# Linear attention in an adaLN block: 64-row tiles for scores and values, Silu from its table, another stage order

## Chip, cores and metric

The kernel runs on all 8 cores of one Trainium2 chip. Each core does 2 of the 16 batch elements and works without the others. The time is the device time of the slowest core, in microseconds (us).

## What is computed

An adaLN block on x of shape (16, 512, 256), with 16 heads of 16 channels and chunks of 64 tokens. Per element:

```
mod = silu(c) @ Wmod                                  # six vectors of 256: shifts, scales, gates
h = layernorm(x) * (1 + ca) + sa
q, k, v = rmsnorm(h @ Wq), rmsnorm(h @ Wk), rmsnorm(h @ Wv);  g = h @ Wg
gt = log_sigmoid(h @ Wgt) / 16                        # one log decay per head and token
# per head and chunk of 64 tokens, bc = cumsum(gt) in the chunk:
o  = (q k^T * exp(bc_i - bc_j) * causal) v  +  (q * exp(bc)) S        # S: state before the chunk
S' = exp(bc_last) * S + (k * exp(bc_last - bc))^T v
x = x + ga * ((silu(g) * rmsnorm(o)) @ Wo)
h = layernorm(x) * (1 + cb) + sb
x = x + gb * sigmoid(xr @ Wr^T) * (relu(xk @ Wk^T)^2 @ Wv^T)          # xr, xk: mixes with the token before
```

## The kernel before

Each core has B = 2 elements e, of T = 512 tokens: 4 tiles t of 128 tokens or 8 chunks, and 256 channels in two halves of 8 heads. PSUM has eight banks, four to an element: `bank(e, n)`.

**The order.** `stage_order()` writes out one list of stages (name, perhaps a part; element). Each engine's block walks this list and issues what it has for each stage, so the list sets the order on every engine and on SyncE's DMA queue. Between engines only semaphores order the work; `wait_ge` stops an engine's whole queue.

**The opening** (to about 77 us). Layer norm, transposes, modulation (L874, L1180), then products with three kinds of weights split in a rounded part and a rest (`project_h`, L860): queries, keys, values, gate g. `second_modulation` computes four modulation columns in bank(1, 3) and `raw_gates` (L915) the two gate vectors there. Log decays are summed and split into bf16 parts (`decay_parts`, L1268). ScalarE fills `arg_rhs` (L637) with 16 operations, `arg_constants`, used as filler between other work. `value_copies` moves the values out of PSUM in a padded form; `key_decays`, `key_tails`, `key_tokens`, `scale_logs`, `key_scale` make the decayed keys `k_dec`; `chunk_products` and `chunk_states` make the states of all chunks, which are copied into block-diagonal form in `state_diags`.

**The loop** (about 77 to 109 us). A unit u is a half and a tile, 8 per element. For each unit and both elements, TensorE makes `exponents(u+1)` (bf16, the decay exponents in bank 2), `attend(u)` (values weighted by probabilities, and the states' part) and `scores(u+1)` (bank 0). ScalarE takes the exponential (L777), VectorE multiplies by the scores (L1386) to give the probabilities of the next unit.

In before, rows of a score tile are 64 tokens by parity of the head: `pair_rows(c, parity)` puts the two chunks' even and odd heads on swapped halves, so that a value product has K = 128 rows (both heads of a pair) and 32 output columns. `q_diag` holds the queries block-diagonally, 8 heads apart, for K = 128 in the scores; one half at a time: SyncE's queue places half 0 before the loop (L485) and half 1 in two steps in it (`scores`, L487). Zeros come from `zero_by_dma` (L455) on the same queue: v_pairs[1], q_diag[1] (after the last weights are rounded, as the staged weights lie there), state_diags (after the gates' product, as the modulation weights lie there).

Silu of g is made as g * exp(min(g, 0) - ln(1 + exp(-|g|))) in the loop: VectorE L1372 and L1379, ScalarE L758, L762, L766, GpSimd L605. So ScalarE needs one table set up to the sigmoid at the end (L798).

After the loop come the head norm (L1077), `attention_out` (L1094), the second layer norm and the feed-forward part.

## Time and profile before

| | us |
|---|---|
| median of 3 runs | 152.15 (151.24 to 152.35) |
| the profiled execution | 150.57 |
| its span, core 5 (cores 146.6 to 149.1) | 149.1 |
| TensorE busy | 122.7 (82%) |
| VectorE busy | 106.1 (71%) |
| ScalarE busy | 92.1 (62%) |
| GpSimd busy | 36.1 (24%) |

PE is TensorE's matmuls, PEld its weight loads, DVE VectorE, ACT ScalarE, POOL GpSimd, SPq the issuing of SyncE's DMAs. An fp32 matmul leaves two records, an fp32r or bf16 one leaves one. "idle <-" names what ended the idle time before an instruction. The granted clock is 1.00 at 2.4 GHz and 0.50 at 1.2 GHz.

### The profile page before, as it was taken

The page shows a single profiled execution, that of the slowest core. Times are in us where ns is not written, and L with a number is a line of the kernel's source. Part 1 is how long each engine was busy: PE and PEld are TensorE (multiplying, and loading weights), DVE is VectorE, ACT ScalarE, POOL GpSimd, SP SyncE. Part 2 cuts the span into 40 slices and gives each one's busy share as a digit, 9 for nine tenths or more (in the row PEclk, how much of TensorE's full clock was granted, in tenths as well). Part 3 has the DMA queues.
Part 4 walks back from the last instruction along what each step waited for, and adds up shares of the span by engine and source line. Part 5 has one row for each costly group of instructions (what it writes and reads, how often), then busy time and mean ns, then how long its engine had stood idle before and what let it go on. Part 6 is the DMA issues. An engine that isn't in the chain of part 4 may idle for free.

```text
span 149.1 us, 3764 instructions; the slowest of 8 cores (146.6 to 149.1 us)
## 1 busy us (share of the span) xinstructions
PE 122.7 (82%) x1239; PEld 86.1 (58%) x1239; DVE 106.1 (71%) x220; ACT 92.1 (62%) x183; POOL 36.1 (24%) x61
## 2 busy tenths in 40 slices
PE   0909979989995698975529999899989995999990
PEld 0209637776794676642226566565557752766980
DVE  5244686609999987699984279962635999799473
ACT  4936159899797856699360979974554143648500
POOL 6655100000000000048990039432000012020060
PEclk9999999999999659999855899999999999999998
DMA  1899983000395534920000201100036000000016
GB/s 23 195 300 313 288 295 145 4 2 0 103 298 162 97 61 139 302 71 2 0 4 9 56 14 28 47 2 4 0 74 217 0 0 0 4 0 0 0 58 225
DMA packets 11411, 13.21 MB, mean 89 GB/s; under 512 B 1952, under 2 KB 8192, under 8 KB 11392
## 3 DMA queue, kind: packets, MB, share of 16 engines
...
q8 instruction: 10, 0.16, 0.5%
...
## 4 chain that ended last, share of the span: by engine, by line
PE 45%; DMA 17%; DVE 13%; issue 9%; SPq 6%; ACT 6%; DVEq 1%; ACTq 0%
PE ps L1037 10%; PE ps L1090 7%; DMA q_diag<-chunk_decay 6%; DMA state_diags<-in_L_wmod 6%; DMA state_diags<-chunk_decay 5%; PE ps L1129 5%; PE ps L1057 4%; SPq L485 3%; PE ps L870 3%; PE ps L1101 2%; PE ps L1080 2%; SPq L509 2%; PE ps L1021 2%; PE ps L878 2%; DVE state_diags L412 2%
## 5 line engine op out<-in xcount | busy, mean ns | idle before, releaser
L1037 PE MATMUL ps<-q_diag,k_buf 128*64 128x256 f32 x128 | 19.1, 426 | 0.0
L1386 DVE TENSOR_TENSOR x_buf<-ps,x_buf 128x512 f32<-128x512 f32 x16 | 10.9, 688 | 7.7 <-PE ps L1037 7.3
L600 POOL TENSOR_TENSOR h_buf<-late,h_buf 128x512 f32<-128x512 f32 x2 | 3.0, 1511 | 50.1 <-ACT chunk_decay L741 50.1
L849 PE MATMUL ps<-chunk_keep 128*128 128x512 bf16 x35 | 11.5, 484 | 3.5 <-DVE chunk_keep L1166 3.5
L1057 PE MATMUL ps<-x_buf,v_pairs 128*32 128x64 f32 x256 | 8.7, 235 | 6.8 <-DVE x_buf L1386 3.5
L777 ACT ACTIVATE x_buf<-ps,kv_scale_log 128x256 f32<-128x256 f32 x32 | 12.5, 477 | 1.2 <-PE ps L1021 1.2
L1057 PEld LDWEIGHTS ps<-x_buf,v_pairs 128*32 128x32 f32 x256 | 5.6, 115 | 12.1 <-issue 12.1
L1037 PEld LDWEIGHTS ps<-q_diag,k_buf 128*64 128x64 f32 x128 | 8.7, 146 | 4.2 <-issue 1.1
L639 ACT ACTIVATE arg_rhs<-mask_rhs,head_bias 128x512 bf16<-128x512 bf16 x16 | 10.4, 712 | 0.0
L398 POOL TENSOR_TENSOR q_diag<-k_buf 128x512 f32<-128x512 f32 x2 | 2.7, 1326 | 27.6 <-ACT k_buf L804 27.6
L849 PEld LDWEIGHTS ps<-chunk_keep 128*128 128x128 bf16 x35 | 4.1, 122 | 8.3 <-issue 6.5
L1129 PE MATMUL ps<-q_diag,w_fk 128*128 128x512 f32 x16 | 7.3, 601 | 1.8 <-DVE q_diag L1430 1.8
L605 POOL TENSOR_TENSOR late<-late 128x512 f32<-128x512 f32 x4 | 5.0, 1281 | 13.7 <-ACT late L766 13.7
L878 PE MATMUL ps<-c_silu,state_diags 128*128 128x2 f32 x32 | 5.4, 299 | 3.5 <-DMA state_diags<-in_L_wmod 3.5
L878 PEld LDWEIGHTS ps<-c_silu,state_diags 128*128 128x128 f32 x32 | 5.4, 261 | 4.5 <-issue 4.4
L387 DVE COPY v_pairs<-ps 64x256 f32<-64x256 f32 x16 | 6.7, 422 | 0.5
L1430 DVE SCALAR_TENSOR_TENSOR q_diag<-q_diag,mu,k_buf 128x512 f32<-128x512 f32 x8 | 6.7, 891 | 0.4 <-DVE q_diag L398 0.4
L1021 PE MATMUL ps<-arg_rhs,arg_lhs 128*64 128x256 bf16 x64 | 5.8, 293 | 1.3 <-ACT h_buf L738 1.1
L1398 DVE TENSOR_TENSOR late<-late 128x512 f32<-128x512 f32 x4 | 2.8, 692 | 5.5 <-ACT late L789 5.5
L862 PE MATMUL ps<-h_hi,w_g 128*128 128x512 f32 x16 | 6.2, 521 | 0.0
L1021 PEld LDWEIGHTS ps<-arg_rhs,arg_lhs 128*64 128x64 bf16 x64 | 3.7, 117 | 4.3 <-issue 3.5
L1129 PEld LDWEIGHTS ps<-q_diag,w_fk 128*128 128x128 f32 x16 | 2.9, 189 | 5.5 <-issue 5.5
...
## 6 DMA issues: line engine op xcount, KB each, us to landing
...
```

Of the source, the lines that this page charges most:

```text
L387: copy(v_pairs[e][pair_rows(c, parity), c, tiles, :, parity * DH:(parity + 1) * DH], v[pair_rows(c, 0), :, :, parity, :]).then_inc(done, 1)
L639: a.activation(arg_rhs[:, h, :].rearrange("p (n c) -> p n c", c=CHUNK), mask_rhs[:].unsqueeze(1).to_broadcast([P, CHUNKS, CHUNK]), ACT.Ide ...
L777: a.activation(probs[e][:, u % 2, cols], bank(e, 2)[:, cols], ACT.Exp, scale=1.0 / GATE_NORM, bias=kv_scale_log[e][:, c, t:t + 1]).then_in ...
L849: mm(dst, chunk_keep[:, 0:P], chunk_keep[:], start=True, stop=True)
L878: last = mm(dst[:, m * B:(m + 1) * B], wmod_sb[:, k, first_col + m * P:first_col + (m + 1) * P], c_silu[:, k, :], start=(k == 0), stop=(k ...
L1021: last = mm(pair_scores(e, 2, c, parity), arg_lhs[e][:, cols], arg_rhs[:, half * HPH + parity:(half + 1) * HPH:2, cols], start=True, stop= ...
L1037: last = mm(pair_scores(e, 0, c, parity), kT[e][:, half, cols], q_diag[e][:, parity::2, cols], start=True, stop=True)
L1057: last = mm(heads_of(e, half)[32 * q:32 * q + 32, cols], v_pairs[e][:, c, t, half * PAIRS + q, :], probs[e][:, u % 2, first:first + CHUNK] ...
L1090: last = mm(place(e, t), lhs[:, t * P:(t + 1) * P], w, start=begin, stop=end)
L1129: last = mm(bank(e, half), w_fk[:, k, half * P:(half + 1) * P], xkT[e][:, k, :], start=(k == 0), stop=(k == HALVES - 1))
L1386: v.tensor_tensor(part, bank(e, 0), part, ALU.mult).then_inc(probs_ready[e], 1)
L1430: v.scalar_tensor_tensor(out=(xrT, xkT)[which][e][:, half, :], in0=shift_d[e][:, half, :], scalar=mu[:, which, half:half + 1], in1=h2T[e][ ...
```

## The change

- **Scores.** `q_diag` becomes `q_masked` [P, halves, 4, T]: four heads apart in a row group of 64. A score product has K = 64 and 64 outputs: four per unit (chunk c, row group r), row group r writing to bank r, columns 0 to 255. Both halves are placed at once, per element, by 8 DMAs of 64 KB (16 for both); the placements in the loop go.
- **Probabilities** have rows by token (both chunks of a tile in their own order), so the exponents are two products of 512 columns for four of 256, and one ScalarE operation for two; `kv_scale_log` needs one small operation for four and `k_dec` one for three.
- **Values.** v_pairs [P, tiles, pairs, 3, 16] keeps a zero block between the two heads; 8 copies of full height replace 16 of half height. A value product has K = 64 and 32 outputs: 16 per unit for 8. The 8 (7 at first) state products stay. The chunk products are 64 per element for 32, of 32 columns for 64, into banks 0 and 1.
- **Places.** Heads of both halves lie in the right halves of banks 0 and 1, so attend(4) waits for heads_out(0), and attention_out for heads_out(1). head_squares is bank 3 for both halves.
- **Silu** is ScalarE's own function, read from PSUM in `gates`. It needs another table set: `silu_table` after decay_logits(1), `exp_table` after gates(1). The Silu stages of the loop go.
- **Zeros.** ScalarE zeroes both v_pairs (1536 columns each) in place of v_pairs[0] and q_diag[0]; the queue zeroes q_masked[0] at the start in place of v_pairs[1], and q_masked[1] and state_diags as before; the latter at stage raw_gates.
- **Order.** second_modulation, raw_gates and the gate products move behind the values and query sums; key_decays, key_tails and key_tokens behind those; gate_copies behind key_tokens(1); decay_sums (SyncE's six small DMAs) behind raw_gates.

```diff
@@ -56,29 +56,29 @@
 
     order = [("norm1_stats", 0), ("norm1", 0), *rhs(0, 1, 2), ("first_modulation", 0), ("norm1_stats", 1),
              ("logit_weights", 0), ("modulate1", 0), (("round_weights", 0), 0), ("norm1", 1), ("decay_logits", 0),
-             ("modulate1", 1), (("round_weights", 1), 0), ("queries", 0), ("decay_logits", 1), *rhs(3),
-             ("queries", 1), ("second_modulation", 0), (("round_weights", 3), 0), *rhs(4, 5)]
-    order += both(*parts("decay_parts", range(2))) + [(("round_weights", 2), 0)] + both("raw_gates")
-    order += rhs(6, 7) + both(*parts("decay_parts", range(2, 7)), "decay_sums")
-    order += [("keys", 0), *rhs(8, 9), ("keys", 1), *rhs(10, 11, 12), ("head_constants", 0), ("gate_signed", 0),
-              ("query_sums", 0), ("query_sums", 1), ("values", 0), *rhs(13, 14, 15), ("values", 1)]
-    order += [("key_decays", 0), (("value_copies", 0), 0),
-                             (("value_copies", 1), 0), (("value_copies", 0), 1), ("key_tails", 0),
-                             (("value_copies", 1), 1), ("gate_copies", 1), ("key_tokens", 0), ("scale_logs", 0), ("key_scale", 0),
-                             ("gate_products", 0), ("gates", 0), ("key_decays", 1),
-                             ("key_tails", 1), ("key_tokens", 1), ("scale_logs", 1), ("key_scale", 1),
-                             ("gates", 1), ("gate_products", 1)]
-    order += [("decay_products", 0), ("chunk_products", 0),
-              ("decay_products", 1), (("exponents", 0), 0), ("chunk_products", 1), (("exponents", 0), 1),
-              (("chunk_states", 0), 0), (("scores", 0), 0), (("scores", 0), 1), ("query_decays", 0),
-              (("chunk_states", 1), 0), (("chunk_states", 0), 1), (("chunk_states", 2), 0), (("probs", 0), 0),
-              (("chunk_states", 1), 1), ("query_decays", 1), (("probs", 0), 1), (("chunk_states", 2), 1)]
+             ("modulate1", 1), (("round_weights", 1), 0), ("queries", 0), ("decay_logits", 1), ("silu_table", 0),
+             *rhs(3), ("queries", 1), (("round_weights", 3), 0)]
+    order += both(*parts("decay_parts", range(2))) + [(("round_weights", 2), 0)] + rhs(4, 5)
+    order += [("keys", 0), *rhs(6), ("keys", 1), *rhs(7, 8)]
+    order += both(*parts("decay_parts", range(2, 7)))
+    order += [("head_constants", 0), ("values", 0), (("value_copies", 0), 0), (("value_copies", 1), 0), *rhs(9, 10),
+              ("values", 1), (("value_copies", 0), 1), (("value_copies", 1), 1), *rhs(11, 12), ("query_sums", 0),
+              ("query_sums", 1), ("second_modulation", 0), ("raw_gates", 0), ("gate_products", 0), *rhs(13, 14, 15),
+              ("gate_products", 1), ("gate_signed", 0), ("gates", 0), ("key_decays", 0), ("gates", 1),
+              ("exp_table", 0), ("key_tails", 0)]
+    order += both("decay_sums")
+    order += [("key_tokens", 0), ("key_decays", 1), ("key_tails", 1), ("scale_logs", 0), ("key_scale", 0), ("decay_products", 0),
+              ("chunk_products", 0), ("key_tokens", 1), ("gate_copies", 1), (("chunk_states", 0), 0),
+              ("scale_logs", 1), ("key_scale", 1), ("query_decays", 0), (("chunk_states", 1), 0),
+              ("decay_products", 1), ("chunk_products", 1), (("exponents", 0), 0), (("chunk_states", 2), 0),
+              (("chunk_states", 0), 1), (("scores", 0), 0), (("exponents", 0), 1), ("query_decays", 1),
+              (("probs", 0), 0), (("chunk_states", 1), 1), (("scores", 0), 1), (("chunk_states", 2), 1),
+              (("probs", 0), 1)]
 
 
     units = 8
-    between = {0: ["gated_outputs", ("silu_size", 0), ("silu_exp", 0)], 1: [("silu_log", 0)], 2: [("silu_gate", 0), ("silu_size", 1)],
-               3: [("heads_out", 0), "query_eps", ("silu_exp", 1)], 4: [("silu_log", 1)],
-               5: [("silu_gate", 1), ("head_eps", 0), ("head_norm", 0)], 6: [("head_eps", 1)], 7: [("heads_out", 1)]}
+    between = {0: ["gated_outputs"], 3: [("heads_out", 0), "query_eps"],
+               5: [("head_eps", 0), ("head_norm", 0)], 6: [("head_eps", 1)], 7: [("heads_out", 1)]}
...
-        LAST_TILES = (1, 3)
+        def chunk_rows(c):
+
+            return slice(CHUNK * c, CHUNK * (c + 1))
+
+        SCORE_COLS = BANK // 2
+
+        def scores_of(e):
+
+            return banks(e, 0)[:, :, 0:SCORE_COLS]
+
+        def heads_of(e):
+
+            return banks(e, 0)[:, :, SCORE_COLS:BANK].rearrange("p c (t n) -> p t c n", t=TILES)
+
+        def by_tile(t):
+
+            return t.rearrange("p (t c n) -> p t c n", t=TILES, c=2)
+
+        def head_squares(e):
...
+            for parity in range(2):
+                copy(v_pairs[e][:, tiles, :, 2 * parity, :], v[:, :, :, parity, :]).then_inc(done, 1)
...
+            zero_by_dma(q_flat[0], q_zeroed[0])
...
+            def raw_gates(e):
+                if e == 0:
 
                     sp.wait_ge(mod_product, 2)
                     sp.wait_ge(gate_product, 1)
...
                 if e == B - 1:
-                    for n in range(B):
-                        sp.wait_ge(q_zeroed[n], 16 if n else 1)
-                        sp.wait_ge(qT_ready[n], 1)
-                    place_queries(0, slice(0, T))
-
-            def place_queries(half, cols):
+                    sp.wait_ge(w_rest, 4)
+                    zero_by_dma(q_flat[1], q_zeroed[1])
+                sp.wait_ge(q_zeroed[e], 16)
+                sp.wait_ge(qT_ready[e], 1)
                 for h in range(HPH):
                     rows = slice(DH * h, DH * (h + 1))
-                    sp.dma_start(q_diag_both[rows, :, h, cols], late_both[rows, :, 2, half, cols]).then_inc(q_placed, 16)
...
+                    sp.dma_start(q_masked[e][rows, :, h % GROUP, :], qT[e][rows]).then_inc(q_placed[e], 16)
...
+            for e in range(B):
+                a.activation(v_pairs[e][:].rearrange("p t a s d -> p (t a s d)"),
+                             zero[:].to_broadcast([P, 3 * TILES * HEADS // 2 * DH]), ACT.Copy).then_inc(v_zeroed[e], 1)
+
+            def silu_table(_):
+                a.preload_act_table_set("silu_and_others")
+
+            def exp_table(_):
+                a.preload_act_table_set("natural_log_exp_and_others")
...
-                a.activation(g_copy[e], banks(e, 2), ACT.Copy).then_inc(gcopy_ready[e], 1)
+                a.activation(g_copy[e], banks(e, 2), ACT.Silu).then_inc(gcopy_ready[e], 1)
...
-                for c in range(2):
-                    cols = slice(c * UNIT // 2, (c + 1) * UNIT // 2)
-                    a.activation(probs[e][:, u % 2, cols], bank(e, 2)[:, cols], ACT.Exp, scale=1.0 / GATE_NORM,
-                                 bias=kv_scale_log[e][:, c, t:t + 1]).then_inc(decay_ready[e], 1)
+                a.activation(probs[e][:, u % 2, :], bank(e, 2), ACT.Exp, scale=1.0 / GATE_NORM,
+                             bias=kv_scale_log[e][:, t:t + 1]).then_inc(decay_ready[e], 1)
...
             def second_modulation(_):
                 pe.wait_ge(wmod2_loaded, 16)
+                pe.wait_ge(kT_ready[1], 2)
                 mod_columns(bank(1, 3), 3 * D)
...
-                pe.wait_ge(kvsq_ready[e], TILES)
-                pe.wait_ge(vpad_ready[e], len(PAIR_PLACES))
+                pe.wait_ge(kvsq_ready[e], 2)
+                pe.wait_ge(vpad_ready[e], 2)
...
-                pe.wait_ge(vpad_ready[e], 2 * len(PAIR_PLACES))
+                pe.wait_ge(kvsq_ready[e], TILES)
+                pe.wait_ge(vpad_ready[e], 4)
...
                     pe.wait_ge(kT_ready[e], half + 1)
+                    if e:
+                        pe.wait_ge(gate_step, 1)
                     project_h(e, bank(e, 2 + half), w_g, half)
...
+                        n = half * TILES + t
                         for q in range(PAIRS):
-                            n = half * CHUNKS + 2 * t
-                            last = mm(bank(e, 1)[32 * q:32 * q + 32, n * 32:(n + 2) * 32],
-                                      k_dec[e][:, t, half * P + 32 * q:half * P + 32 * q + 32],
-                                      v_pairs[e][:, :, t, half * PAIRS + q, :],
-                                      start=True, stop=True)
+                            for c in range(2):
+                                last = mm(bank(e, c)[32 * q:32 * q + 32, n * 32:(n + 1) * 32],
+                                          k_dec[e][chunk_rows(c), t, half * P + 32 * q:half * P + 32 * q + 32],
+                                          v_pairs[e][chunk_rows(c), t, half * PAIRS + q, 0::2, :],
+                                          start=True, stop=True)
...
-                for c, parity in PAIR_PLACES:
+                    pe.wait_ge(decay_ready[e], u)
+                for c in range(2):
                     cols = chunk_cols(t, c)
-                    last = mm(pair_scores(e, 2, c, parity), arg_lhs[e][:, cols],
-                              arg_rhs[:, half * HPH + parity:(half + 1) * HPH:2, cols], start=True, stop=True)
+                    last = mm(bank(e, 2)[chunk_rows(c), :].rearrange("p (h n) -> p h n", h=HPH), arg_lhs[e][:, cols],
+                              arg_rhs[:, half * HPH:(half + 1) * HPH, cols], start=True, stop=True)
...
-                    last = mm(pair_scores(e, 0, c, parity), kT[e][:, half, cols],
-                              q_diag[e][:, parity::2, cols], start=True, stop=True)
+                    for r in range(2):
+                        last = mm(bank(e, r)[chunk_rows(c), 0:SCORE_COLS].rearrange("p (h n) -> p h n", h=GROUP),
+                                  kT[e][chunk_rows(r), half, cols], q_masked[e][chunk_rows(r), half, :, cols],
+                                  start=True, stop=True)
...
                     pe.wait_ge(pool_step[e], 1)
+                    pe.wait_ge(ohalf_ready[e], 1)
...
+                for parity in range(2):
+                    for q in range(PAIRS):
+                        head = 2 * q + parity
+                        for c in range(2):
+                            last = mm(place(q, c),
+                                      v_pairs[e][chunk_rows(c), t, half * PAIRS + q].rearrange("p s d -> p (s d)")[
+                                          :, parity * DH:parity * DH + 2 * DH],
+                                      probs[e][chunk_rows(c), u % 2, head * CHUNK:(head + 1) * CHUNK],
+                                      start=(parity == 0), stop=(parity == 1 and t + c == 0))
...
+                        last = mm(place(q, c), state_diag[e][:, half, n - 1, 32 * q:32 * q + 32],
+                                  q_dec[e][half][:, chunk_cols(t, c)], start=False, stop=True)
...
                 pe.wait_ge(gated_ready[e], 1)
                 if k == 0:
-                    pe.wait_ge(probs_ready[e], 2 * TILES)
+                    pe.wait_ge(ohalf_ready[e], 2)
...
-                for c, parity in PAIR_PLACES:
-                    v.tensor_scalar(kv_scale_log[e][pair_rows(c, parity), c, :], kv_log[e][pair_rows(c, 0), :], -0.5, None,
-                                    ALU.mult).then_inc(prep_step[e], 1)
+                v.tensor_scalar(kv_scale_log[e][:], kv_log[e][:], -0.5, None, ALU.mult).then_inc(prep_step[e], 1)
...
+                v.tensor_tensor(k_dec[e].rearrange("p t (h d) -> p (t h) d", d=DH),
+                                banks(e, 0).rearrange("p b (h d) -> p (b h) d", d=DH),
+                                k_tail[e][:].unsqueeze(2).to_broadcast([P, TILES * HEADS, DH]),
+                                ALU.mult).then_inc(kdec_ready[e], 1)
...
+                    for c in range(2):
+                        v.tensor_tensor(
+                            kv_new[e].rearrange("p a e (t c) -> p c a t e", c=2)[:, c],
+                            bank(e, c)[:, 0:CHUNKS * 32].rearrange("p (a t e) -> p a t e", a=HALVES, t=TILES),
+                            head_block[:].unsqueeze(1).unsqueeze(1).to_broadcast([P, HALVES, TILES, 32]),
+                            ALU.mult).then_inc(state_step[e], 1)
```

## Rows read from the trace of the kernel before

**Rows 1.** The page: busy time of the engines, and VectorE's product of the probabilities

```profile
PE 122.7 (82%) x1239; PEld 86.1 (58%) x1239; DVE 106.1 (71%) x220; ACT 92.1 (62%) x183; POOL 36.1 (24%) x61
...
L1386 DVE TENSOR_TENSOR x_buf<-ps,x_buf 128x512 f32<-128x512 f32 x16 | 10.9, 688 | 7.7 <-PE ps L1037 7.3
```

**Rows 2.** The chain of waits in order of time: start us, us, what

```profile
38.56 8.68 DMA q_diag<-chunk_decay
...
56.78 8.17 DMA state_diags<-chunk_decay
...
77.34 0.66 PE ps L1057 x16
...
85.33 0.44 PE ps L1021 x8
...
87.37 0.25 PE ps L1057 x8
87.62 0.11 PE ps L1060 x8
...
87.95 1.01 PE ps L1037 x8
88.97 0.44 PE ps L1021 x8
...
108.82 0.61 ACT late L782
```

**Rows 3.** The timeline of SyncE's queue, 20 to 110 us

```profile
47.36 5.14 SPq L485 DMA_DIRECT2D q_diag<-late  x8
```

**Rows 4.** Windows: TensorE's busy us (instructions), granted clock, DMA share, GB/s

```profile
49.50:56.00 6.50, 5.75 (x18) 0.50 0.44 78
...
73.50:83.00 9.50, 6.16 (x82) 0.50 0.05 11
83.50:109.00 25.50, 24.90 (x542) 1.00 0.08 19
```

**Rows 5.** The timeline of TensorE, 22 to 50 us: start, us, line, idle before

```profile
33.02 1.96 PE L922 MATMUL ps<-state_diags,k_buf 128*128 128x512 f32 x4 [0.59 <-DVE mod_cols L1184]
...
46.21 0.40 PE L942 MATMUL ps<-w_v,h_lo 128*128 128x256 f32 x2
48.44 0.20 PE L958 MATMUL ps<-head_sel_neg,split 128*64 128x16 bf16 x2 [1.83 <-DVE v_pairs L387]
```

**Rows 6.** The timeline of TensorE, 50 to 78 us

```profile
58.21 0.63 PE L971 MATMUL ps<-ident,k_buf 128*128 128x128 f32 x4 [0.42 <-ACT k_tail L708]
...
62.03 1.10 PE L998 MATMUL ps<-v_pairs,x_buf 128*32 128x64 f32 x64
```

**Rows 7.** The timeline of VectorE, 22 to 80 us

```profile
33.76 0.69 DVE L1226 TENSOR_TENSOR w_v<-q_diag,w_v 128x512 fp32r<-128x512 f32 x1 [0.99 <-ACT w_v L657]
...
46.52 7.21 DVE L387 COPY v_pairs<-ps 64x256 f32<-64x256 f32 x16
...
61.78 2.13 DVE L1329 TENSOR_TENSOR x_buf<-ps,k_tail 128x512 f32<-128x512 f32 x3 [0.24 <-DVE k_tail L1320]
...
65.50 2.28 DVE L1354 TENSOR_TENSOR_SCAN state<-chunk_decay,late 128x512 f32<-128x512 f32 x1
...
71.57 1.57 DVE L1354 TENSOR_TENSOR_SCAN state<-chunk_decay,late 128x512 f32<-128x512 f32 x1
73.07 1.69 DVE L1339 TENSOR_TENSOR late<-late,h_buf 128x512 f32<-128x512 f32 x1
```

**Rows 8.** The timeline of ScalarE, 0 to 22 us

```profile
1.06 1.28 ACT L626 ACT_TABLE_LOAD   x1 [1.06 <-PEq L1481]
3.32 0.21 ACT L628 ACTIVATE c_tmp<-cT_sb 128x4 f32<-128x4 f32 x1 [0.98 <-DMA cT_sb<-in_L_c]
```

**Rows 9.** The timeline of ScalarE, 22 to 80 us

```profile
49.95 1.28 ACT L686 ACTIVATE gate<-gate 64x512 f32<-64x512 f32 x2
...
59.57 0.20 ACT L714 ACTIVATION_READ_ACCUMULATOR h_buf<-ps 128x1 f32 x1
```

174 lines of the change are left out of this document (43 added, 131 removed).

## The prediction

> **What bounds the kernel now.** I read the page first, then the chain of waits, then the timelines of TensorE, ScalarE and VectorE between 22 and 78 us, then windows with the granted clock. TensorE is busy 82% of the span [rows 1], but that is an average over two stages with different limits. The chain [rows 2] shows them. From 38.56 us it is not a compute engine that sets the end, but SyncE's queue: the 2 MB zeroing of q_diag[1] (8.68), eight query placements (5.14, [rows 3]), six rows for arg_rhs, then the zeroing of state_diags (8.17), which ends at 65.0, where ScalarE goes on. From there VectorE carries it: its timeline [rows 7] has the k_dec of element 1 at 61.78 and hardly a gap until the last state copies end at 77.2, and TensorE waits for it. The loop proper begins with attend(0) of element 1 at 77.34 and ends with the square at 108.82: 31.5 us in which TensorE alone sets the time. Its clock was at the lower level (1.2 GHz, 0.50) from about 73.5 to 83 and at 2.4 GHz after that [rows 4], so some 3 us of the loop is paid to the clock.
>
> **The loop.** One pair of units (both elements) takes 85.33 to 88.97, 3.64 us: exponents 0.44 for both, and twice attend 0.58 (87.37 to 87.95) and scores 1.02 [rows 2]. A score product is 128 rows deep and 64 wide, so four of them go in two column tiles as two waves: 0.16 to get going and 0.86 of streaming. With 64-row tiles the four products fall on four separate quarters and two banks. If they run together, one wave of 0.43 remains: 0.59, a gain of 0.43. The other way is that row tiles take turns: products (c0,r0), then (c0,r1) with (c1,r0), then (c1,r1), three waves, 1.45, a loss of 0.43. The trace has no tile of fewer than 128 rows, so this is unknown; the nearest rows are column tiles, and these plainly overlap (8 records of attend in 0.11). I take one wave. The Trainium skill (TensorE: Matmul & The Clock Gate, Part 3) says that tiles in different row groups run concurrently too; no row here shows it.
>
> Attend gets 16 value products in place of 8, on eight tiles in place of four. Together they stream 0.22 as now; if they only keep the present pace of 8 records per 0.11, they take 0.44. I take 0.22, as each tile has the same work as now. But the tile shape now changes once more inside attend (64x32 for values, 128x32 for states), and a change of shape shows as 0.25 for the first group against 0.11: +0.14. Exponents are two products of 512 columns for four of 256, which is the same. Net gain 0.43 - 0.14 = 0.29 per element and unit, 15.5 of them after the loop begins: **-4.5**. (Bounds: -6.7 without the extra switch; +12 if row tiles take turns in both, 0.43 + 0.14 + 0.22 each.)
>
> One wait is new in it. The heads of half 0 and half 1 now share one place, so attend(4) waits for heads_out(0). VectorE's queue has probs(4) of element 1 (0.69, [rows 1]) and then heads_out of element 0 (0.69) ahead of that; TensorE has only 0.44 of exponents to do after the last scores. With 0.2 to start and 0.1 to return: 1.7 - 0.5 = **+1.2**, once. Bounds 0 and 1.9, if element 1 is held as well.
>
> The Silu steps leave the loop (ScalarE 12, VectorE 8, GpSimd 4 operations), and ScalarE's exponents become one operation for two. In the loop they lay beside TensorE, which sat idle there for under 0.2 us after 83.5: worth 0. The second-half query placements (16 DMAs) lay beside it too: 0. After the loop attention_out waits for heads_out(1) instead of the probabilities; head_norm on TensorE takes longer than that: 0.
>
> **The opening.** Here the order changes most, and here a cost appears. I walk the new order with durations of before.
>
> 1. silu_table puts a table load of 1.28 [rows 8] on ScalarE after decay_logits(1), ahead of w_v. VectorE was waiting for w_v (0.99, [rows 7]), so its whole queue shifts by 1.28.
> 2. VectorE began the value copies at 46.52 [rows 7]. Three operations before it move behind (two for gates, two sums: 2.4 in all), +1.28: 45.4. Copies are 8 for 16, full height at the same duration, 0.45 from start to start (7.21 for 16): 3.6, until 49.0. The query sums (1.2) come next, and only then second_modulation: ready at 50.4.
> 3. TensorE no longer has the modulation and the gates' product between queries and keys (30.6 to 34.4; the gates' product began at 33.02, [rows 5]), so the values end at 42.0 instead of 46.6, and the modulation product at 43.9. raw_gates needs mod_ready and waits until **50.4**: 6.5 us idle. Everything behind it on that queue waits: both gate products, key_decays, key_tokens.
> 4. In before, a pause of 1.83 [rows 5] preceded a fall to 1.2 GHz at about 49.3, and the clock was up again by 56.5 [rows 4], some 6 us after work came back. I expect the same: raw_gates takes 3.4 instead of 1.7 (its row has 1.96 with the fill), until 53.8; the gate products (1.4 a half at full clock, 12 passes of 512 columns) end at 57.9 and 60.7 instead of 56.8 and 61.5. Of that, 1.7 + 1.3 = 3.0 is the clock. So far nothing is lost in sum. But in before key_decays(0), key_tokens(0) and key_decays(1) were done ahead or in between; now they all stand behind the gates, because Silu and Exp need different tables.
> 5. Silu of element 1 until 61.75, exp_table 1.28 until 63.05, key_tails 0.22, transposes and squares (58.21 to 59.77 before, [rows 6, 9]) until 64.95, key_tails(1) 0.2. From the squares' end to k_dec was 2.0 (59.77 to 61.78); three small VectorE operations fewer make it 1.5: k_dec(0) at 66.65. One operation for three: 1.2 instead of 2.13, until 67.9.
> 6. chunk_products(0) 1.1 [rows 6] (twice the calls, half the columns, twice the tiles; bounds 0.6 and 2.2), then key_tokens(1) on TensorE, held by it: 1.3, squares 0.93: 71.3. ScalarE then has gate_copies in its way, 1.28 and 0.63 [rows 9], which lay in idle time before: 73.2. Then 1.5 and 1.2 again: k_dec(1) done at **75.9**, against 63.9.
> 7. What follows on VectorE took 64.9 to 77.34 in before, 12.4, with GpSimd at work beside it (a scan of 2.28 and one of 1.57, a query decay of 1.69 where its twin takes 0.69, [rows 7]). Without that it is about 10.6. GpSimd's work is moved along, not removed; I take 11.5. The loop begins at 87.4 instead of 77.34: **+10.1**.
>
> SyncE's queue is not what is late any more. It zeroes q_masked[0] early, places element 0's queries at about 30 to 35, zeroes q_masked[1] from 39.9 to 48.6 (VectorE's w_g is 1.3 later), places 8 more until 53.7 and zeroes state_diags as soon as raw_gates is done, until about 62. decay_sums is queued behind this and behind the last three arg_constants (56.8), and lands by 63. All that is before 75.9 and costs 0; with the gates out of the way it would be the bound.
>
> A table load's own row says 1.28. What comes behind one is hidden here: the first load ends at 2.34, and the next operation at 3.32 waited for a DMA [rows 8], so at most 0.98 more. I take 0. The Trainium skill (ScalarE: Activation LUTs, What ACT_TABLE_LOAD costs) has about 1.38 of drain in addition for every switch. By the row the two loads cost 2.6, by that page 5.3, an estimate from its figures.
>
> **The sum.** +10.1 - 4.5 + 1.2 = +6.8. The profiled execution took 150.57 (span 149.1), so 157.4 for such an execution. The median of the runs, 152.15, lies 1.6 above it: **159.0**. The likeliest case's own range is 155 to 162: 10.6 to 12.4 for VectorE (1 each way), the clock in step 4 (3 less if it stays at 2.4 GHz), loop bounds.
>
> **Rivals.**
> - *The gates do not hold the keys (faster).* One mechanism: second_modulation's wait in step 3. If VectorE gets to it so early enough that TensorE does not pause, 6.5 us of idle and 3.0 of half clock fall away, less 0.3 for the modulation itself: 9.2. The opening is 0.9 late and the sum is -2.4; with VectorE unhindered -3.3: 148.9 to 149.8. For it: the value copies are the larger part of what stands ahead, and a full-height copy with another stride has no row of its own. Against it: every one of its operations ahead of the modulation is a measured row. It decides from the point where the opening is under 3.3 us late; for 1% of gain under 1.8. Chance 0.12.
> - *In part (no change).* TensorE keeps 2.4 GHz and half of the pause goes: +6.8 - 3 - 3.2 = +0.6, 152.8. Chance 0.10.
> - *Tables cost more (slower).* 0.98 behind each load, both on the path: +2.0, 161.0. Chance 0.13. The drain that the Trainium skill (ScalarE: Activation LUTs) states would be of this kind.
> - *Row tiles take turns (slower still).* The loop is 12.2 longer instead of 4.5 shorter: 175.7. For it: nothing in the trace excludes it. Against: column tiles overlap fully. Chance 0.05.
> - Forecast: 0.60.
>
> **Numbers.** About 1% is what a measurement of this kernel can tell from no change. Faster by over 1% 0.12, within 1% 0.10, slower 0.78. The range leaves out the case of turn-taking tiles, most of the fastest, and the ends of the others: 151.5 to 164.0.
>
> **What would show it.** TensorE idle for some 6 us before the gates' product (now L922), ended by VectorE's mod_cols, and the lower clock after it; the first k_dec near 66.6 and the second near 75; the first attend of element 1 near 87; scores at about 0.6 for four products, a pair at 3.06 or so; one idle piece of about 1.2 before attend(4); no chunk_decay or placement DMA on the chain after 56 us. I am wrong in the opening if the modulation comes through early or if ScalarE slips the key tails ahead of the table; wrong in the loop if scores stay at 1.0; wrong altogether if the loop begins before 80.

## The result, and the profile after

| | before | after |
|---|---|---|
| executions | 149.9 to 152.4 | 160.97 and 161.01; eight more, 165.5 to 167.8 |
| ratio, with its 95% interval | | 1.066 (1.056 to 1.077), from the two |
| median of all | 151.65 | 166.57 |
| span of the core in the account below (core 5 in both) | 149.1 | 159.0 |

The change makes the kernel slower by some 10 us. In eight of the ten executions two to four of the cores were held at a lower granted clock and took longer, so the ratio is made from the two without such cores. The profiled execution is one of the eight: its cores 2, 3, 6 and 7 have 0.81 wherever the others have 1.00, from about 56 us on. So the loop is read from core 5, which has 1.00 there. The opening is read from core 3, the page's own; its row at 0.81 from 55.9 to 63.3 us stands with the windows below, and where it matters core 5 stands beside it.

The page after, its engines, and the spans of the two cores; they answer to [rows 1]:

```profile
PE 131.3 (80%) x1591; PEld 86.0 (52%) x1591; DVE 94.2 (57%) x196; ACT 83.5 (51%) x157; POOL 30.6 (19%) x57
```

```profile
core 3: 165.0 us, clock 0.810
...
core 5: 159.0 us, clock 0.851
```

GpSimd, VectorE and ScalarE all have less to do than before (30.6, 94.2 and 83.5 us for 36.1, 106.1 and 92.1), and yet the time grew. TensorE's busy time rose from 122.7 to 131.3 us, on a core whose clock is lower, and its share went from 82% to 80%. Less work was not less time: what grew are the waits ahead of the loop.

TensorE of core 3, 40 to 92 us (start, us, line, idle before); it answers to [rows 5, 6]:

```profile
41.38 1.84 PE L848 MATMUL ps<-c_silu,state_diags 128*128 128x2 f32 x16
49.37 3.75 PE L893 MATMUL ps<-state_diags,gate 128*128 128x512 f32 x4 [6.14 <-DVE mod_cols L1156]
...
61.90 0.72 PE L940 MATMUL ps<-ident,k_buf 128*128 128x128 f32 x4 [1.73 <-ACT k_tail L691]
...
66.53 1.54 PE L970 MATMUL ps<-v_pairs,x_buf 64*32 64x32 f32 x128 [2.73 <-DVE x_buf L1295]
68.06 1.94 PE L940 MATMUL ps<-ident,k_buf 128*128 128x128 f32 x8
...
76.05 1.54 PE L970 MATMUL ps<-v_pairs,x_buf 64*32 64x32 f32 x128 [5.43 <-DVE x_buf L1295]
...
89.23 0.50 PE L1028 MATMUL ps<-x_buf,v_pairs 64*32 64x64 f32 x32 [2.03 <-DVE x_buf L1334]
```

The modulation's product ends at 43.2, TensorE stands still for 6.14, and then the gates' product takes 3.75 for 1.96. Two more pauses, 2.73 and 5.43, are those for the decayed keys of each element. The first attend of element 1 starts at 89.23 (88.01 on core 5), where before it was 77.34 [rows 2].

VectorE of the same core, answering to [rows 7]:

```profile
44.91 2.74 DVE L389 COPY v_pairs<-ps 128x256 f32<-128x256 f32 x8
...
48.89 0.23 DVE L1156 TENSOR_SCALAR mod_cols<-ps 128x4 f32<-128x4 f32 x2
...
65.16 1.23 DVE L1295 TENSOR_TENSOR x_buf<-ps,k_tail 128x1024 f32<-128x1024 f32 x1 [0.24 <-DVE k_tail L1290]
...
74.68 1.22 DVE L1295 TENSOR_TENSOR x_buf<-ps,k_tail 128x1024 f32<-128x1024 f32 x1 [0.24 <-DVE k_tail L1290]
...
76.42 2.30 DVE L1320 TENSOR_TENSOR_SCAN state<-chunk_decay,late 128x512 f32<-128x512 f32 x1
78.89 2.88 DVE L413 COPY state_diags<-state 32x448 f32<-32x448 f32 x2 [0.17 <-DVE state L1320]
...
83.97 1.69 DVE L1320 TENSOR_TENSOR_SCAN state<-chunk_decay,late 128x512 f32<-128x512 f32 x1
85.83 2.21 DVE L413 COPY state_diags<-state 32x448 f32<-32x448 f32 x2 [0.17 <-DVE state L1320]
```

Here is what TensorE waited for: value copies (L389) until 47.65, two query sums (L1225), and only then mod_cols at 48.89. And here is what the loop waits for: the second k_dec (L1295) ends at 75.90, and VectorE's queue is full from there until 89.

ScalarE of the same core, answering to [rows 8, 9]:

```profile
60.24 1.28 ACT L618 ACT_TABLE_LOAD   x1
61.53 0.22 ACT L691 ACTIVATE k_tail<-ps 128x64 f32<-128x64 f32 x1
...
70.97 1.28 ACT L669 ACTIVATE gate<-gate 64x512 f32<-64x512 f32 x2
72.34 0.63 ACT L671 ACTIVATE gate<-gate 64x512 f32<-64x512 f32 x1
```

k_tail starts 1.29 after the start of the second table load. gate_copies stand at 70.97 to 72.97, between the squares and the scale of element 1.

SyncE's queue of the same core, answering to [rows 3]; the last line is decay_sums:

```profile
48.19 5.00 SPq L480 DMA_DIRECT2D q_masked<-late  x8
...
55.77 6.35 SPq L494 DMA_DIRECT2D arg_rhs<-split  x6
```

The loop on core 5, one pair of units at 2.4 GHz and the one pause; it answers to the loop's part of [rows 2]:

```profile
95.09 0.62 PE L988 MATMUL ps<-arg_rhs,arg_lhs 128*64 128x512 bf16 x4
95.65 0.46 PE L1028 MATMUL ps<-x_buf,v_pairs 64*32 64x64 f32 x32
96.03 0.43 PE L1036 MATMUL ps<-late,state_diags 128*32 128x64 f32 x16
96.39 0.66 PE L1003 MATMUL ps<-q_masked,k_buf 64*64 64x256 f32 x8
...
98.33 0.62 PE L988 MATMUL ps<-arg_rhs,arg_lhs 128*64 128x512 bf16 x4
...
103.20 0.46 PE L1028 MATMUL ps<-x_buf,v_pairs 64*32 64x64 f32 x32 [1.02 <-DVE late L1340]
```

Windows of core 5 after (the columns as in [rows 4], with the other engines' busy time ahead of the granted clock, DMA share and GB/s):

```profile
88.00:94.50 6.50, 6.49 (x156) 3.15 (x156) 1.78 (x3) 1.38 (x3) 2.52 (x3) 0.50 0.01 3
94.50:118.00 23.50, 22.36 (x685) 11.93 (x682) 11.53 (x18) 11.70 (x20) 0.00 (x0) 1.00 0.01 3
140.00:159.00 19.00, 15.36 (x87) 12.34 (x85) 12.39 (x20) 6.47 (x10) 3.28 (x3) 0.83 0.17 57
```

The lower clock lasts until 94.5 here, as it did until 83.5 before [rows 4]: 6.5 us of the loop for 6.2. In the last 19 us the granted clock is 0.83. The same core of before, in its last 19 us:

```profile
130.00:149.00 19.00, 15.16 (x93) 12.17 (x91) 13.20 (x21) 7.10 (x12) 3.59 (x3) 0.98 0.16 56
```

And core 3 after, in the opening and in the loop, as an instance of the four cores with 0.81 in place of 1.00:

```profile
55.90:63.30 7.40, 5.67 (x55) 4.07 (x53) 0.18 (x1) 4.87 (x11) 0.00 (x0) 0.81 0.73 210
...
94.50:118.00 23.50, 22.57 (x596) 10.95 (x588) 10.89 (x17) 10.87 (x18) 0.00 (x0) 0.81 0.01 3
```

### The profile page after: what moved, and what is told of

Read it like the earlier page. It is cut to its first block, busy times and chain, and to the rows that moved or that the text cites. A ratio compares the mean times of both kernels' runs of the same rounds, so it can differ in the third digit from the quotient of the medians.

```text
span 165.0 us, 4351 instructions; the slowest of 8 cores (159.0 to 165.0 us)
## 1 busy us (share of the span) xinstructions
PE 131.3 (80%) x1591; PEld 86.0 (52%) x1591; DVE 94.2 (57%) x196; ACT 83.5 (51%) x157; POOL 30.6 (19%) x57
## 3 DMA queue, kind: packets, MB, share of 16 engines
q1 hardware_dynamic: 11520, 14.02, 30.4%
## 4 chain that ended last, share of the span: by engine, by line
PE 55%; DVE 16%; issue 14%; ACT 6%; DMA 5%; DVEq 1%; SPq 1%; ACTq 0%
PE ps L1062 8%; PE ps L1003 6%; PE ps L832 5%; PE ps L1101 5%; DMA state_diags<-in_L_wmod 5%; PE ps L1073 4%; PE ps L1028 4%; PE ps L1036 4%; PE ps L1052 3%; PE ps L988 3%; PE ps L840 3%; PE ps L893 2%; PE ps L848 2%; DVE state_diags L413 2%; PE ps L970 2%
## 5 line engine op out<-in xcount | busy, mean ns | idle before, releaser
L1334 DVE TENSOR_TENSOR x_buf<-ps,x_buf 128x512 f32<-128x512 f32 x16 | 11.0, 690 | 12.9 <-PE ps L1003 12.7
L1003 PE MATMUL ps<-q_masked,k_buf 64*64 64x256 f32 x128 | 13.7, 508 | 3.1 <-DVE late L1311 3.1
L744 ACT ACTIVATE x_buf<-ps,kv_scale_log 128x512 f32<-128x512 f32 x16 | 10.2, 683 | 11.7 <-PE ps L988 11.6
L1028 PEld LDWEIGHTS ps<-x_buf,v_pairs 64*32 64x32 f32 x512 | 5.4, 121 | 11.5 <-issue 11.4
L622 ACT ACTIVATE arg_rhs<-mask_rhs,head_bias 128x512 bf16<-128x512 bf16 x16 | 10.8, 736 | 0.0
L1028 PE MATMUL ps<-x_buf,v_pairs 64*32 64x64 f32 x512 | 8.3, 249 | 3.0 <-DVE x_buf L1334 2.0
L1101 PE MATMUL ps<-q_masked,w_fk 128*128 128x512 f32 x16 | 8.8, 704 | 1.0 <-DVE q_masked L1377 1.0
L893 PE MATMUL ps<-state_diags,gate 128*128 128x512 f32 x4 | 3.8, 1094 | 6.1 <-DVE mod_cols L1156 6.1
L988 PE MATMUL ps<-arg_rhs,arg_lhs 128*64 128x512 bf16 x32 | 7.0, 515 | 0.1
L1377 DVE SCALAR_TENSOR_TENSOR q_masked<-q_masked,mu,k_buf 128x512 f32<-128x512 f32 x8 | 6.7, 891 | 0.4 <-DVE q_masked L399 0.4
L1003 PEld LDWEIGHTS ps<-q_masked,k_buf 64*64 64x64 f32 x128 | 4.0, 159 | 5.6 <-issue 4.3
L734 ACT ACTIVATE state_diags<-state 32x224 f32<-32x224 f32 x8 | 4.4, 597 | 3.9 <-DVE state L1320 3.9
```

What stands on the lines that cost most here:

```text
L622: a.activation(arg_rhs[:, h, :].rearrange("p (n c) -> p n c", c=CHUNK), mask_rhs[:].unsqueeze(1).to_broadcast([P, CHUNKS, CHUNK]), ACT.Ide ...
L744: a.activation(probs[e][:, u % 2, :], bank(e, 2), ACT.Exp, scale=1.0 / GATE_NORM, bias=kv_scale_log[e][:, t:t + 1]).then_inc(decay_ready[e ...
L988: last = mm(bank(e, 2)[chunk_rows(c), :].rearrange("p (h n) -> p h n", h=HPH), arg_lhs[e][:, cols], arg_rhs[:, half * HPH:(half + 1) * HPH ...
L1003: last = mm(bank(e, r)[chunk_rows(c), 0:SCORE_COLS].rearrange("p (h n) -> p h n", h=GROUP), kT[e][chunk_rows(r), half, cols], q_masked[e][ ...
L1028: last = mm(place(q, c), v_pairs[e][chunk_rows(c), t, half * PAIRS + q].rearrange("p s d -> p (s d)")[:, parity * DH:parity * DH + 2 * DH] ...
L1101: last = mm(bank(e, half), w_fk[:, k, half * P:(half + 1) * P], xkT[e][:, k, :], start=(k == 0), stop=(k == HALVES - 1))
```

## The account by cores

The mean over the cores tells more than the slowest one, since the cores of before differ by up to 3.6 us at one place, and those of other runs by up to 5.6. Each number is a mean of the times at which the cores reach a place in one profiled execution; cores at 0.81 from the opening on are left out (four cores of after and of the run gatecopies, two of again). "Last attend" is the start of its last product. With such a scatter a difference of means under 1 us says little; where a stretch within one core answers the question, it is given in the text.

| | k_dec(1) ends | first attend of element 1 | last attend | end |
|---|---|---|---|---|
| before | 61.5 | 75.7 | 107.0 | 148.1 |
| after | 75.2 | 88.6 | 117.8 | 159.6 |
| again | 74.9 | 88.3 | 117.6 | 157.9 |
| fill | 72.7 | 86.1 | 115.2 | 157.0 |
| gatecopies | 72.7 | 86.1 | 114.4 | 155.1 |
| tables | 77.0 | 90.3 | 119.2 | 160.3 |
| modearly | 68.8 | 82.2 | 111.0 | 151.8 |
| both | 68.2 | 81.5 | 110.3 | 150.8 |
| nosilu | 61.1 | 75.0 | 105.5 | 145.7 |
| tiles | 57.8 | 74.4 | 104.8 | 145.2 |
| tiles_again | 57.6 | 74.0 | 104.7 | 145.1 |
| tiles_narrow | 58.4 | 74.7 | 105.2 | 145.7 |

From before to after, by means: the opening +12.9, the loop -2.0, what follows it +0.6.

## Experiments

Theory 1 is the prediction's: the 64-row tiles gain by themselves, and the loss lies in the opening, in second_modulation's wait, the clock behind it, the tables and gate_copies. The rival theory 2 is in each expectation.

### The tiles alone

Order of the stages and the Silu by logarithms stay as in before; scores, values, exponents, states and key products are those of the change.

```diff
 # against after
-             ("modulate1", 1), (("round_weights", 1), 0), ("queries", 0), ("decay_logits", 1), ("silu_table", 0),
-             *rhs(3), ("queries", 1), (("round_weights", 3), 0)]
+             ("modulate1", 1), (("round_weights", 1), 0), ("queries", 0), ("decay_logits", 1), *rhs(3),
+             ("queries", 1), ("second_modulation", 0), (("round_weights", 3), 0), *rhs(4, 5)]
...
-                a.activation(g_copy[e], banks(e, 2), ACT.Silu).then_inc(gcopy_ready[e], 1)
+                a.activation(g_copy[e], banks(e, 2), ACT.Copy).then_inc(gcopy_ready[e], 1)
...
-    between = {0: ["gated_outputs"], 3: [("heads_out", 0), "query_eps"],
+    between = {0: ["gated_outputs", ("silu_size", 0), ("silu_exp", 0)], 1: [("silu_log", 0)], 2: [("silu_gate", 0), ("silu_size", 1)],
```

> The 64-row tiles, the probabilities by token rows and the places that go with them, alone: stage order and Silu by logarithms are those of before, no table load is added, and queries are placed per element before the loop. Theory 1 (the order with its gates and tables is what costs, the tiles gain): a pair of units 3.24 us instead of 3.64, 1.0 lost at attend(4), so about 2 us faster than before, 1 to 3 more if the opening follows SyncE's queue, which zeroes state_diags some 4 us earlier: 146.5 to 149.5 us. Theory 2 (the tiles themselves cost, by a lower granted clock or by row tiles that take turns): 153 us or more, with the loop no shorter than 31 us.

Measured: 149.53 (149.20 to 155.51), ratio 0.987 (0.980 to 0.994). Theory 1: this half of the change gains, by 2 us, and beats both kernels. It was taken again in more rounds, with a twin:

```diff
-                for c in range(2):
-                    last = mm(bank(e, 2)[chunk_rows(c), :]..., arg_rhs[:, half * HPH:(half + 1) * HPH, cols], ...)
+                for part in range(2):
+                    for c in range(2):
+                        heads = slice(part * HPH // 2, (part + 1) * HPH // 2)   # 256 columns a product
```

> The kernel that kept the stage order and the Silu by logarithms of before and took only the 64-row tiles took 149.53 against 151.07 for before, in 3 rounds. Taken again in 5 rounds beside its twin with narrow exponents. Theory 1 (the loop is shorter by 0.4 a pair of units): 0.98 to 0.99 of before again, interval below 1. Theory 2 (the gain was the luck of a few executions): within 0.5% of before.

> As tiles_again, with the exponents as four products of 256 columns for two of 512. In the loop of before, exponents take 0.54 from their start to the next group's start and the scores ahead of them 0.92 instead of 1.02; in the changed kernels 0.55 and 0.60. Theory 1 (two wide products and four narrow ones cost the same, and the part of a pair's gain that is missing lies in the scores ahead of the exponents and in attend): pair 3.24 and the time of tiles_again within 0.3 us. Theory 2 (wide products are dearer, by 0.12 a pair): pair 3.12, the time 0.9 us below tiles_again.

Measured: 149.30, 0.989 (0.984 to 0.995), and the twin 149.18, 0.989 (0.984 to 0.994). The gain of about 1% holds, with intervals below 1. Wide and narrow exponents cost the same (theory 1). TensorE of core 1, tiles and then its twin: exponents of a pair, and the wait at attend(4) in the first:

```profile
86.27 0.62 PE L1011 MATMUL ps<-arg_rhs,arg_lhs 128*64 128x512 bf16 x4
88.53 0.46 PE L1051 MATMUL ps<-x_buf,v_pairs 64*32 64x64 f32 x32 [1.63 <-DVE late L1381]
```

```profile
86.47 0.63 PE L1012 MATMUL ps<-arg_rhs,arg_lhs 128*64 128x256 bf16 x8
```

The k_dec of element 1 is done 3.7 earlier than in before (57.8 for 61.5), thanks to one operation for three and eight copies for sixteen, and yet the loop begins only 1.3 earlier. The chain of waits of tiles (core 3) says why:

```profile
37.95 8.69 DMA q_masked<-chunk_decay
...
59.99 3.05 DMA arg_rhs<-split
```

This is SyncE's queue again, as in before: the zeroing of q_masked[1], 16 query transfers, and behind them decay_sums, which lands at 63.04. That this queue bounds it is read from the chain and was not tried by moving it. In the loop this kernel waits 1.63 to 1.84 at attend(4) against 1.02 in after, and its loop is 30.4 long for 28.8 in modearly, where the Silu steps are gone. A part of that is the clock: on cores 0, 3, 4 and 5 the granted clock is 0.50 once more behind this wait (core 0: from 91.9 to 95.3), and their loops take 31.1 to 31.4, those of the four others 29.3 to 29.6.

### The modulation back between queries and keys

```diff
-             *rhs(3), ("queries", 1), (("round_weights", 3), 0)]
-    order += both(*parts("decay_parts", range(2))) + [(("round_weights", 2), 0)] + rhs(4, 5)
+             *rhs(3), ("queries", 1), ("second_modulation", 0), (("round_weights", 3), 0)]
+    order += both(*parts("decay_parts", range(2))) + [(("round_weights", 2), 0), ("raw_gates", 0)] + rhs(4, 5)
...
-              ("query_sums", 1), ("second_modulation", 0), ("raw_gates", 0), ("gate_products", 0), *rhs(13, 14, 15),
+              ("query_sums", 1), ("gate_products", 0), *rhs(13, 14, 15),
```

TensorE's waits that go with these places move with them.

> The changed kernel with second_modulation and raw_gates back between queries and keys, on all engines. Theory 1 (TensorE stands 6 to 7 us before the gates' product for VectorE's mod_cols, and all keys behind it): the pause goes, key_tails(0) comes 6.4 us earlier, the loop as well, about 155 us (153 to 156.5). Theory 2 (the wait only shows where time would be lost anyway, at the tables, the zeroing or the value copies): 159 us or more.

Measured: 154.88, ratio 1.022 (1.015 to 1.030), so theory 1. TensorE of core 4:

```profile
32.68 3.15 PE L892 MATMUL ps<-state_diags,gate 128*128 128x512 f32 x4 [0.59 <-DVE mod_cols L1156]
...
70.19 1.54 PE L970 MATMUL ps<-v_pairs,x_buf 64*32 64x32 f32 x128 [5.60 <-DVE x_buf L1295]
```

The pause ahead of the gates' product is 0.59, as in before [rows 5] (its 3.15 is the clock, at 0.50 on this core from 33.3 on), and k_dec(1) comes 6.4 earlier than in after (75.2 to 68.8). That is the price of the two stages' place, the clock included. What is left of the loss against tiles is 5.4 us; by the means the loop begins 7.8 later than in tiles, and being shorter gives 1.6 back. What differs in the opening are the keys behind the gate products and the two tables. The loads' rows are 2.6 together; how the rest divides was not tried, so that it is the order of the keys is argued and not shown.

With gate_copies moved too (the edit of gatecopies, below):

> As modearly, and gate_copies on ScalarE directly behind gates(0) instead of behind key_tokens(1). Theory 1 (both lie on the one chain to the second k_dec): 1.9 us less than modearly, about 153 us. Theory 2 (ScalarE is not what is late there): the same as modearly within 0.5 us.

Measured: 155.09, 1.023 (1.016 to 1.031), so theory 2: by the means k_dec(1) is 0.7 earlier (68.8 to 68.2), and in the time nothing of it can be seen. ScalarE of core 4, modearly and then both, shows why:

```profile
51.57 1.01 ACT L713 ACTIVATE late<-ps 128x1024 f32<-128x1024 f32 x1
53.39 1.02 ACT L713 ACTIVATE late<-ps 128x1024 f32<-128x1024 f32 x1 [0.81 <-PE ps L832]
```

```profile
48.23 1.01 ACT L713 ACTIVATE late<-ps 128x1024 f32<-128x1024 f32 x1
...
51.29 1.02 ACT L713 ACTIVATE late<-ps 128x1024 f32<-128x1024 f32 x1
```

Between the two Silu only 0.81 is idle, and gate_copies needs some 2.0: the second Silu now starts 3.06 behind the first for 1.82, so 1.2 of the 1.9 is paid there. From the start of k_dec(0) to the end of k_dec(1) a core takes 8.7 to 8.9 for 10.7 to 10.9.

### The clock: work in the pause

```diff
-              ("query_sums", 1), ("second_modulation", 0), ("raw_gates", 0), ("gate_products", 0), *rhs(13, 14, 15),
+              ("query_sums", 1), ("second_modulation", 0), (("keep_clock", 26), 0), ("raw_gates", 0), ("gate_products", 0), *rhs(13, 14, 15),
...
-                keep_clock(count, bank(1, 2))
+                if count == 26:
+                    pe.wait_ge(kT_ready[0], 2)
+                    keep_clock(count, bank(0, 2))
+                else:
+                    keep_clock(count, bank(1, 2))
```

> The changed kernel with 26 idle products of 512 columns (5.6 us) on TensorE in the pause before raw_gates; their result is not used. Theory 1 (the pause costs its length and then the lower clock): granted clock 1.00 in the gates' products, which end 2.4 us sooner, about 159 us. Theory 2 (the clock there costs nothing on the path, or the fillers bring the clock down elsewhere): within 0.5 us or slower.

Measured: 159.74 and 160.54, ratio 1.060 (1.051 to 1.069). TensorE of core 5, first after, then fill with its 26 idle products:

```profile
47.58 3.75 PE L893 MATMUL ps<-state_diags,gate 128*128 128x512 f32 x4 [6.14 <-DVE mod_cols L1156]
```

```profile
41.53 5.77 PE L819 MATMUL ps<-chunk_keep 128*128 128x512 bf16 x26
47.81 1.96 PE L893 MATMUL ps<-state_diags,gate 128*128 128x512 f32 x4 [0.51 <-DVE mod_cols L1160]
```

mod_cols is as late as in after (47.81 for 47.58), so nothing but the clock differs. The gates' product takes 1.96 for 3.75, and from its start to k_tail on ScalarE core 5 takes 9.99 for 12.83: the clock's price in this place is 2.8 on the core of the sum, and 1.8 to 2.8 on the four cores of after without 0.81 (all of fill take 10.0). At k_dec(1) it is 2.5 by the means (75.2 to 72.7). The whole time fell by 0.8, which the interval does not tell from nothing.

### gate_copies out of ScalarE's way

```diff
-              ("gate_products", 1), ("gate_signed", 0), ("gates", 0), ("key_decays", 0), ("gates", 1),
+              ("gate_products", 1), ("gate_signed", 0), ("gates", 0), ("gate_copies", 1), ("key_decays", 0), ("gates", 1),
...
-              ("chunk_products", 0), ("key_tokens", 1), ("gate_copies", 1), (("chunk_states", 0), 0),
+              ("chunk_products", 0), ("key_tokens", 1), (("chunk_states", 0), 0),
```

> The changed kernel with gate_copies (ScalarE, 1.9 us) directly behind gates(0), where ScalarE waits for the second gate product. Theory 1 (it lies on the chain to the second k_dec): 1.9 us less than the changed kernel. Theory 2 (something else is as late): within 0.5 us of it.

> The changed kernel as it is, for a reference on the same chip as the next three. Both theories: 161 to 162 us.

Measured: 164.43 (164.19 to 165.15) against 166.49 (161.59 to 168.47) for after again. Both profiles have cores at 0.81, and these medians can't be compared: a gain in the time is not shown. ScalarE of core 0: gate_copies lie between the two Silu now (from 57.07 on), and the scale of element 1's keys starts at 70.94 without them:

```profile
70.94 0.30 ACT L703 ACTIVATE kv_sumsq<-kv_sumsq,eps_rms 128x8 f32<-128x8 f32 x1
```

From the start of k_dec(0) to the end of k_dec(1) every core takes 8.8 for 10.7 to 10.8, so the 1.9 of gate_copies was on the path there, which is theory 1 for the place. The second Silu comes 0.3 later for it, since ScalarE waited there anyway. By the means k_dec(1) is done at 72.7 for 74.9, and the end is at 155.1 for 157.9.

### Two more table loads

```diff
             def exp_table(_):
                 a.preload_act_table_set("natural_log_exp_and_others")
+                a.preload_act_table_set("silu_and_others")
+                a.preload_act_table_set("natural_log_exp_and_others")
```

> The changed kernel with two more table loads behind exp_table. Theory 1 (a load costs its row, 1.28 us, all of it on the path here): 2.6 us more. Theory 2 (about 1.4 us of drain besides for every load): 5.3 us more. Theory 3 (not on the path): 0.

Measured: 169.08 (163.88 to 170.48). The medians can't be compared here either. ScalarE of core 1:

```profile
59.51 1.28 ACT L618 ACT_TABLE_LOAD   x1
60.80 1.28 ACT L619 ACT_TABLE_LOAD   x1
62.09 1.28 ACT L620 ACT_TABLE_LOAD   x1
63.38 0.22 ACT L693 ACTIVATE k_tail<-ps 128x64 f32<-128x64 f32 x1
```

Three loads and the first operation behind them: 1.28 each, and nothing between. From the end of the second Silu to k_tail every core takes 3.9 for 1.3 in after, so 2.6 for two loads of 2.56 by their rows, and all of it is on the path: by the means k_dec(1) is 1.8 later than in after, though the gates' product is 0.8 earlier there (47.6 for 48.4). Theory 1: a load costs its row. The Trainium skill (ScalarE: Activation LUTs, What ACT_TABLE_LOAD costs) has about 1.38 of drain beside it; by that two loads would have cost 5.3, an estimate from its figures, and this case's traces don't agree with that.

### Before without its Silu steps

```diff
-    between = {0: ["gated_outputs", ("silu_size", 0), ("silu_exp", 0)], 1: [("silu_log", 0)], 2: [("silu_gate", 0), ("silu_size", 1)],
-               3: [("heads_out", 0), "query_eps", ("silu_exp", 1)], 4: [("silu_log", 1)],
-               5: [("silu_gate", 1), ("head_eps", 0), ("head_norm", 0)], 6: [("head_eps", 1)], 7: [("heads_out", 1)]}
+    between = {0: ["gated_outputs"], 3: [("heads_out", 0), "query_eps"],
+               5: [("head_eps", 0), ("head_norm", 0)], 6: [("head_eps", 1)], 7: [("heads_out", 1)]}
...
-                dve.wait_ge(pool_step[e], half + 2)
-                v.tensor_tensor(g_copy[e][:, half], heads_of(e, half), g_log[e][:, half],
+                v.tensor_tensor(g_copy[e][:, half], heads_of(e, half), g_copy[e][:, half],
```

> The kernel before with its Silu left out: the 24 operations of the loop on ScalarE, VectorE and GpSimd go, and the heads are multiplied by g itself. Theory 1 (they lay beside TensorE, worth 0): within 0.5 us of before. Theory 2 (they hold the probabilities back or slow VectorE through GpSimd): 1.5 to 3 us faster.

Measured: 149.95, ratio 0.986 (0.976 to 0.995), so 2 us and not nothing. In before, TensorE of core 1 waits twice in the loop for the probabilities:

```profile
90.53 0.43 PE L1057 MATMUL ps<-x_buf,v_pairs 128*32 128x64 f32 x16 [0.32 <-DVE x_buf L1386]
...
94.68 0.32 PE L1057 MATMUL ps<-x_buf,v_pairs 128*32 128x64 f32 x8 [0.68 <-DVE x_buf L1386]
```

The order puts silu_size and silu_log of both elements ahead of them on VectorE. In nosilu no such wait is left on that core, and the mean loop is 30.5 for 31.3. These 0.8 are what the edit shows. The rest of the 2 us lies elsewhere: 0.9 behind the loop (40.2 for 41.1), where six of before's eight cores were at 0.81 in the last 17 us and two of nosilu's, and 0.7 ahead of it, of which 0.5 is there already at the gates' product (30.5 for 31.1), before any Silu step. Those parts can't be laid to the edit.

## Why the prediction was right, and where it was not

**The verdict and the side.** 159.0 was forecast, and the two executions of the ratio took 161.0: slower, and the pause and the order it names are there. The median of all ten, 166.57, lies above the range, for the level of 0.81, which the forecast did not have. The account below is core 5's, on which the sum was made; its span was to be 149.1 + 6.8 = 155.9 and was 159.0.

| | forecast | core 5 |
|---|---|---|
| start of the loop, element 1 | +10.1 | 88.01 - 77.34 = +10.7 |
| first attend to the head norm | -4.5 + 1.2 = -3.3 | 29.75 - 32.22 = -2.5 |
| head norm to the end | 0 | 41.2 - 39.5 = +1.7 |
| sum | +6.8 | +9.9 |

(The head norm starts at 109.56 before and at 117.76 after.)

**Steps 1 to 3** held in kind. They are compared here on core 3, where the forecast was made from core 5, and the cores differ by more than some of the terms: VectorE's w_v is at 34.58 on core 3 and 32.8 on core 5, for 33.8 in before, so it can't size the 1.28 of step 1. The copies were cheaper than put (2.74 for 3.6; 0.34 each), so the modulation was ready at 49.1 for 50.4 and the pause 6.14 for 6.5, on both cores. Taking the wait away gave 6.4 at k_dec(1) by the means: the pause with its clock is the largest single part of the loss, as said, though the rival had it at 9.2.

**Step 4**, the lower clock: it came, and cost 2.8 on core 5 where 3.0 was put (fill); on the others 1.8 to 2.8. It ended between 52.9 and 54.6 us on the four cores without 0.81, as the gate products were getting on. Later stretches at a lower clock, however, were not in the sum: on core 5 the granted clock is 0.50 from about 64 to 94.5, through the chunk products and transposes.

**Step 5** held to 1.5 us, 1.0 of it the earlier start of the gates' product (49.37 for 50.4): Silu of element 1 ends at 60.23 (61.75), the table at 61.52 (63.05), k_dec(0) starts at 65.16 (66.65). The term for the tables was right: 1.28 each and no more.

**Step 6** gave back that 1.5. Chunk products took 1.54 for 1.1 and element 1's transposes to the end of its squares 2.9 for 2.2, both below 2.4 GHz, and the rest behind the squares was 0.3 longer. So k_dec(1) ends at 75.90 on core 3, forecast 75.9, by errors that cancel, and by luck in the core: on core 5 it ends at 74.69. That gate_copies are in the way was right (gatecopies: 2.0 from k_dec to k_dec).

**Step 7 is the term of the opening that was mis-sized.** 11.5 was put for VectorE's work from k_dec(1) to the loop, with 10.6 and 12.4 as bounds; it took 13.3 or 13.4 on every core (on core 5 from 74.69 to 88.01). Two savings were real. Element 0's product with head_block now stands ahead of k_dec(1), so before's stretch is 12.4 without it and 13.4 with it, and the query decay that ran at 1.69 [rows 7] fell to 0.72. But the rest grew by as much. On core 5 the state copies went from 2.11 and 1.81 to 2.86 and 2.21, the second scan from 1.57 to 1.69, two waits of 0.17 came in, and the probabilities of element 1 stand behind the last copies now: attend starts 1.19 behind their end, where before it was 0.14. In part this is core 5 of before, on which the copies ran well: by the means of before's cores they took 2.4 and 2.1, and the whole stretch 14.2, so against the mean 0.8 was saved and not 1.9.

The same operation of VectorE has two durations, and the rows tie them to GpSimd. The scan on core 3 of before, with no GpSimd record beside it, and, from core 1 of tiles, a scan that starts just ahead of GpSimd's product:

```profile
63.60 1.21 DVE L1354 TENSOR_TENSOR_SCAN state<-chunk_decay,late 128x512 f32<-128x512 f32 x1
```

```profile
59.87 1.21 DVE L1343 TENSOR_TENSOR_SCAN state<-chunk_decay,late 128x512 f32<-128x512 f32 x1
59.89 2.26 POOL L588 TENSOR_TENSOR h_buf<-late,h_buf 128x512 f32<-128x512 f32 x1 [44.03 <-ACT chunk_decay L733]
```

There the scan keeps its 1.21 and GpSimd's product takes 2.26, where the next one, at 62.41, takes 1.27. In after GpSimd's product starts first (76.17 on core 3), and the scan at 76.42 takes 2.30. So whichever starts second waits, as these rows have it; no run took GpSimd's work away from this place.

Core 5 hides a part of the miss. Its k_dec(1) was at 63.9 in before, while the eight cores' mean is 61.5. On core 5 k_dec(1) came 10.8 later (12.0 were forecast) and the stretch behind it changed by -0.1 (-1.9 were forecast); so +10.7 is near +10.1 by two errors that cancel. Against the mean the opening is 12.9 later.

**The loop.** The main mechanism was right. Row tiles run together: scores take 0.60 for four products (forecast 0.59), and 16 value products 0.38, attend 0.74 for 0.58 (forecast 0.72). The pair fell to 3.24, not to 3.06. The mis-sized term is the gain on the scores, put at 0.43 twice: the chain of [rows 2] counts 0.44 for exponents and 1.01 for both scores, but from start to start the second scores took 0.92 and the exponents 0.54, so the two gains are 0.42 and 0.32, and the exponents take 0.55 now. Less 0.32 for attend, a pair gains 0.40 and not 0.58, which is 1.4 over 7.75 pairs. tiles_narrow showed that the form of the exponents has no part in it.

The wait at attend(4) came, 1.02 for 1.2. The Silu steps' removal was put at 0, "under 0.2 us idle"; the window [rows 4] itself had 24.90 busy of 25.50, so 0.6 idle on core 5 and 1.0 on core 1, and nosilu gave 0.8 in the loop by the means. This miss and that of the pair cancel in part: -3.3 + 1.4 - 0.2 - 0.6 = -2.7, near the -2.5 measured.

**After the loop** 0 was put. The mean is +0.6, and +1.7 on core 5, where the granted clock fell to 0.83 in the end, as that of most cores of before had. The run again shows that this is the clock and not the change: its core 5 has 1.00 until 155.6 and takes 39.5 from the head norm to the end, as in before. Nothing in the forecast allowed for that level of the clock. So of the +9.9 on core 5, 1.7 is not the change's.

**SyncE's queue** was not the bound in after: decay_sums was issued by 62.1, and no placement or chunk_decay transfer is on the chain of waits from 50 us to the loop. With the gates out of the way it is the bound, as said, by the chain of tiles.

**Rivals.** Row tiles taking turns: excluded by the 0.60. Tables that cost more: their 161.0 is the very time that was measured, and yet they are excluded by the three loads; the missing 2 us are in the terms above. Gates that don't hold the keys: the pause was there. The forecast's range held the 161.0 of the ratio.
